# Second FFN's down projection multiplied as integers: eight products per tile and a scaled sum on VectorE

## The chip, the cores and the metric

The kernel runs on one core of a Trainium2 chip. The metric is the device time of one execution in microseconds (us); before the change it is 2791.31 us, the median of three runs (2790.16 to 2792.41).

The core has a matrix engine (TensorE, PE), a vector engine (VectorE, DVE), an engine for activation functions (ScalarE, ACT), a general one (GpSimd, POOL) and one that here only issues transfers (SyncE, SP). Matrix products land in PSUM, eight banks of 128 x 512 floats; everything else lives in SBUF.

## The reference, cut to what matters

Two layers on two batches of 512 tokens with 512 channels. Layer 0 is a Mamba2 scan and an FFN with ternary weights, layer 1 is an attention and an FFN with int4 weights. What matters is the last one. Its weights are integers from -8 to 7, with one float scale for each output row and each group of 128 inputs:

```python
W[o, i] = q[o, i] * s[o, i // 128]
gate = x @ Wg.T ; up = x @ Wu.T          # 512 -> 1792
h = silu(gate) * up                       # 1792 = 14 blocks of 128
y = h @ Wd.T                              # 1792 -> 512
```

For the down projection the scale depends on the output channel and on the block f of 128 hidden values, so y[o] = sum over f of s[o, f] * (sum over i in block f of q[o, i] * h[i]).

## The kernel before, in words

All arrays are kept transposed: channels on the 128 partitions, the 512 tokens in the free dimension. Weights come in tiles of 128 x 512, one DMA each, into a ring of six buffers (`raw`). Precision comes from splitting: a float is written as a high part (rounded to fp32r by a copy) and a low part (the rest), and a product of two floats is made of three matrix products (`split3`, L330): low input times high weight, high input times low weight, high times high. Each is 128 x 128 by 128 x 512. A weight tile has four blocks of 128 columns, so a tile costs 12 products.

In the second FFN (`kind == 1`) a weight tile n passes these stages: SP loads it (`load_tile`, L395) and its row of scales, spread over 128 partitions (L2087, `q_scale`); VectorE multiplies the integers by the scales into `w_f` (`scale_tile`, L1490); ScalarE copies `w_f` into `w_hi` (`make_hi`, L408); POOL subtracts for `w_lo` (`make_lo`, L423); TensorE multiplies. `w_f`, `w_hi` and `w_lo` are rings of three tiles. The first FFN has ternary weights, which are exact in fp32r; there is no low part, a tile costs 8 products, and the scale of an output channel is applied at the end.

The tiles of an FFN are ordered gate 0, up 0, then gate f, up f, down f-1 for f = 1 to 13, then down 13: 42 tiles in 14 stages. Gate f and up f sum over the 512 channels into a bank each (banks `FG + f % 2`, `FU + f % 2`). ScalarE takes silu of the gate bank (`gs`), VectorE multiplies with the up bank (`hf`, L1513), ScalarE copies the high part (`hh`, L1464), VectorE subtracts for the low part (`hl`, L1516). Down f multiplies `hh` and `hl` with block k of its tile into bank `FDN + k`, k = 0 to 3. Over all 14 down tiles the products of a bank are summed in PSUM: only the first clears the bank and only the last ends the sum. Then ScalarE takes silu of the four banks (`gg`, L1478), and VectorE makes `gt` = gg times the mixed input (L1530) and `xo` = gt plus the residual (L1532), which is stored.

Every engine has its own queue, in the order in which its program is written; nothing else orders the work but semaphores. VectorE's queue in stage f is: the scalings of the three tiles that lie three ahead, `hf`, `hl`. In batch 0 VectorE makes the low parts of the next batch's input (`xl`, L504) behind the last stage, ahead of `gt`; TensorE goes on with the next batch's first projections (L332 to L334) and a product for the step sizes (L697). The next batch begins with 16 short convolutions: three taps on VectorE each (L618, target `BT` or `CT`), a first tap and a silu on ScalarE (L608, L777), and between them a chain for the step sizes `dtx` (VectorE L794, L796, ScalarE L735 and others).

## Time and profile before

| | |
|---|---|
| profiled execution, its own time | 2792.17 us |
| its span in the profile | 2790.3 us |
| median of the three runs | 2791.31 us |
| TensorE busy | 2687.1 us, 96% |
| VectorE busy | 1939.3 us, 70% |
| ScalarE busy | 1465.8 us, 53% |
| POOL busy | 1444.3 us, 52% |

The second FFN lies at about 1294 to 1409 us for batch 0 and 2666 to 2781 us for batch 1. A row of the timeline gives the start in us, the length in us, the engine, the line, the operation, what it writes and reads, how many operations are merged in it, and in brackets how long the engine had stood still and what released it. Two operations in a row overlap a little in such records, so the distance between two starts, the pitch, says more than the length. Products on TensorE are pipelined: each is shown with 0.39 us while one starts every 0.23 us.

### The profile page before, as it was taken

What the parts mean: (1) busy time and instruction counts of PE and PEld (TensorE: products, weight loads), DVE (VectorE), ACT (ScalarE), POOL (GpSimd) and SP (SyncE); (2) the same over time, 40 slices, a digit from 0 to 9 for tenths busy, and PEclk for the clock granted to TensorE, in tenths of its full rate; (3) what the DMA queues carried; (4) which work ended last, traced back from release to release, by engine and by line L of the source; (5) the groups of instructions that cost most, each with busy time, mean ns of one, the idle gap of its engine ahead of it and who ended that gap; (6) DMA issues with size and microseconds to landing.
All of it is one profiled execution on the core that took longest, in us unless ns stands there. A gap on an engine that the chain in (4) does not pass through costs nothing.

```text
span 2790.3 us, 42727 instructions
## 1 busy us (share of the span) xinstructions
PE 2687.1 (96%) x15534; PEld 2145.5 (77%) x15534; DVE 1939.3 (70%) x2956; ACT 1465.8 (53%) x2999; POOL 1444.3 (52%) x1046
## 2 busy tenths in 40 slices
PE   6999999999999899999999999999999998999998
PEld 4788888888887678767877888888888786786687
DVE  4899999999993442254478999999999725412534
ACT  5655555555655442284375555555555554324733
POOL 3576666666660234354465666667666403333543
PEclk9999999999999999999999999999999999999999
DMA  3344444444434322213624444444444352222064
GB/s 103 132 148 148 148 148 157 149 149 147 160 120 129 89 83 80 78 48 112 186 86 154 146 165 149 148 145 150 148 148 148 110 151 75 83 81 80 5 173 129
DMA packets 163214, 347.90 MB, mean 125 GB/s; under 512 B 19648, under 2 KB 21440, under 8 KB 162496
## 3 DMA queue, kind: packets, MB, share of 16 engines
q1 hardware_dynamic: 156096, 334.57, 37.7%
q10 hardware_dynamic: 6912, 10.61, 1.1%
...
q14 instruction: 80, 0.66, 0.1%
...
## 4 chain that ended last, share of the span: by engine, by line
PE 83%; DVE 10%; ACT 4%; issue 2%; POOL 0%; DMA 0%; ACTq 0%; DVEq 0%
PE ps L332 15%; PE ps L334 15%; PE ps L333 15%; PE ps L982 4%; PE ps L1004 4%; PE ps L1006 4%; PE ps L1005 4%; PE ps L970 3%; PE ps L987 3%; PE ps L1393 3%; PE ps L1394 3%; PE ps L958 2%; DVE ps L1182 2%; PE ps L1720 2%; DVE s_tok L1236 2%
## 5 line engine op out<-in xcount | busy, mean ns | idle before, releaser
L427 POOL TENSOR_TENSOR w_lo<-raw,w_hi 128x512 fp32r<-128x512 f32 x576 | 844.7, 1475 | 662.8 <-ACT w_hi L420 662.4
L420 ACT ACTIVATE w_hi<-raw 128x512 fp32r<-128x512 f32 (+1 forms) x660 | 412.7, 627 | 521.3 <-PE ps L334 280.4
L332 PE MATMUL ps<-xl,w_hi 128*128 128x512 f32 x1472 | 597.8, 406 | 16.6 <-DVE xl L504 6.4
L334 PE MATMUL ps<-xh,w_hi 128*128 128x512 f32 x1472 | 577.3, 392 | 0.0
L333 PE MATMUL ps<-xh,w_lo 128*128 128x512 f32 x1472 | 575.7, 391 | 0.0
L1182 DVE TENSOR_TENSOR_SCAN ps<-eL,ident 128x512 f32<-128x512 f32 x256 | 458.4, 1791 | 0.5
L1091 ACT ACTIVATE Xd<-Xk,to_end 128x64 f32<-128x64 f32 x768 | 222.0, 338 | 355.7 <-DVE Xk L1174 355.7
L1294 POOL TENSOR_TENSOR yacc<-yacc,ysq 128x512 f32<-128x512 f32 x112 | 145.0, 1295 | 433.0 <-ACT ysq L1110 433.0
L332 PEld LDWEIGHTS ps<-xl,w_hi 128*128 128x128 f32 x1472 | 277.9, 189 | 80.8 <-issue 11.6
L334 PEld LDWEIGHTS ps<-xh,w_hi 128*128 128x128 f32 x1472 | 277.5, 189 | 62.3
L333 PEld LDWEIGHTS ps<-xh,w_lo 128*128 128x128 f32 x1472 | 278.5, 189 | 56.6 <-issue 3.0
L1206 DVE SCALAR_TENSOR_TENSOR hs<-ps,jp,hs 128x509 f32<-128x509 f32 (+2 forms) x384 | 285.8, 744 | 41.5 <-ACT hs L1069 33.7
L1285 POOL TENSOR_TENSOR Ce<-CT,eC 128x768 f32<-128x768 f32 x128 | 235.9, 1843 | 0.0
L1004 PE MATMUL ps<-w_hi,yl 128*128 128x512 f32 x512 | 215.1, 420 | 2.3 <-DVE yl L1196 2.3
L1006 PE MATMUL ps<-w_hi,yh 128*128 128x512 f32 x512 | 202.2, 395 | 0.0
L1005 PE MATMUL ps<-w_lo,yh 128*128 128x512 f32 x512 | 201.9, 394 | 0.0
L982 PE MATMUL ps<-Mm,Xk 128*64 128x128 f32 x2048 | 186.1, 280 | 9.0 <-DVE Ss L1219 9.0
L1190 DVE TENSOR_TENSOR Mm<-ps,GT 128x512 f32<-128x512 f32 x256 | 175.6, 686 | 4.4
L427 POOL TENSOR_TENSOR w_lo<-w_f,w_hi 128x512 fp32r<-128x512 f32 x84 | 112.6, 1342 | 118.6 <-ACT w_hi L420 118.5
L982 PEld LDWEIGHTS ps<-Mm,Xk 128*64 128x64 f32 x2048 | 120.4, 137 | 55.9 <-issue 55.9
L332 PE MATMUL ps<-q1l,w_hi 128*128 128x512 f32 x384 | 158.9, 414 | 0.0
L987 PE MATMUL ps<-Ce,Ss 128*64 128x128 f32 x1536 | 152.0, 275 | 0.0
...
## 6 DMA issues: line engine op xcount, KB each, us to landing
...
eL<-step_decay SPq DMA_DIRECT2D x128, 512.0 KB, 4.2
eC<-chunk_decay SPq DMA_DIRECT2D x128, 384.0 KB, 4.6
...
```

Source lines behind the costliest of these rows:

```text
L332: pe.matmul(out, hi, xlo, start=first, stop=False)
L333: pe.matmul(out, lo, xhi, start=False, stop=False)
L334: return pe.matmul(out, hi, xhi, start=False, stop=last)
L420: act.activation(m.w_hi[:, n % RING, :], src, ACT.Copy).then_inc(s.hi_ready, 1)
L427: pool.tensor_tensor(m.w_lo[:, n % RING, :], src, m.w_hi[:, n % RING, :].bitcast(F32), ALU.subtract).then_inc(s.lo_ready, 1)
L982: mm = pe.matmul(out, m.Xk[:, c, r, :], m.Mm[:, k % 2, r, c * P:(c + 1) * P], start=True, stop=c == 0)
L1004: pe.matmul(out, m.yl[:, k % 2, cols], hi, start=t == 0, stop=False)
L1005: pe.matmul(out, m.yh[:, k % 2, cols], lo, start=False, stop=False)
L1006: mm = pe.matmul(out, m.yh[:, k % 2, cols], hi, start=False, stop=t == NT - 1)
L1182: dve.tensor_tensor_scan(m.ps[:, LB, :], m.eL[:, k % 2, r * T:(r + 1) * T], m.ident4[:, :], 0.0, ALU.mult, ALU.add).then_inc(s.scanned, 1)
L1206: dve.scalar_tensor_tensor(m.hs[:, k % 2, 3 - tap:T], m.ps[:, HB, 0:T - (3 - tap)], tile_param(m, o, tap, k), m.hs[:, k % 2, 3 - tap:T], A ...
L1285: pool.tensor_tensor(m.Ce[:, k % 2, :, :], m.CT[:, k % NT, P:T].unsqueeze(1).to_broadcast([P, 2, LATER]), m.eC[:, k % 4, :, :], ALU.mult). ...
```

## The change

The integers from -8 to 7 are exact in fp32r too. The down tiles are now multiplied as they are: no scaling on VectorE, no low part on POOL, and 8 products instead of 12. Since the scale differs from block f to block f, the products of two down tiles may not be summed in PSUM. Each down tile overwrites the four banks, and VectorE multiplies each bank by a column of scales (one value per partition, in `fs`) and adds it to a sum in SBUF (`fx`, which is free there). TensorE waits before each bank until VectorE has read it (`down_acc`), VectorE waits until it is written (`down_mm`, for the last bank `w_used`). The additions for tile f-2 stand in VectorE's queue in stage f, after the scalings and before `hf`. Those for down 12 stand behind the last stage, those for down 13 behind `xl` of the next batch. ScalarE's last silu reads `fx`.

The scales' rows are now only those of gate and up, and their ring has four buffers instead of six; SP waits for `w_scaled` before it refills one. A raw buffer behind a down tile is free once its high part is made. `fs` grows by 56 columns.

```diff
+def scaled_number(n):
+    i = n - BASE_FFN1
+    return i - max(0, (i - 2) // 3)
+
+def down_tile(n):
+    i = n - BASE_FFN1
+    return i == N_FFN - 1 or (i >= 4 and i % 3 == 1)
+
+def exact(n):
+    return ternary(n) or (int4(n) and down_tile(n))
...
 def load_tile(sp, m, s, at, n, src):
-    if n >= RAW and ternary(n - RAW):
+    if n >= RAW and exact(n - RAW):
         sp.wait_ge(s.hi_ready, at.tiles + (n - RAW + 1))
...
 def make_hi(act, m, s, at, n):
     act.wait_ge(s.w_used, at.tiles + (n + 1))
-    if int4(n):
-        act.wait_ge(s.w_scaled, at.scaled + (n - BASE_FFN1 + 1))
+    if int4(n) and not down_tile(n):
+        act.wait_ge(s.w_scaled, at.scaled + (scaled_number(n) + 1))
         src = m.w_f[:, n % RING, :]
     else:
         act.wait_ge(s.w_loaded[n % RAW], (at.rounds + (n // RAW + 1)) * 16)
         src = m.raw[:, n % RAW, :]
-        if ternary(n):
+        if exact(n):
             src = src.bitcast(I32)
...
         for k in range(KX):
-            mm = ffn_times(pe, m, kind, n, m.ps[:, FDN + k, :], k, m.hh[:, parity, :], m.hl[:, parity, :], f == 0, f == MF - 1)
+            if kind == 0:
+                mm = ffn_times(pe, m, 0, n, m.ps[:, FDN + k, :], k, m.hh[:, parity, :], m.hl[:, parity, :], f == 0, f == MF - 1)
+            else:
+                if f:
+                    pe.wait_ge(s.down_acc, o.d + ((f - 1) * KX + k + 1))
+                mm = ffn_times(pe, m, 0, n, m.ps[:, FDN + k, :], k, m.hh[:, parity, :], m.hl[:, parity, :], True, True)
+                if k < KX - 1:
+                    mm.then_inc(s.down_mm, 1)
         mm.then_inc(s.w_used, 1)
...
     act.wait_ge(s.w_used, o.at.tiles + (o.base + N_FFN + RING))
     for k in range(KX):
-        act.activation(m.gg[:, k, :], m.ps[:, FDN + k, :], ACT.Silu,
+        if kind == 1:
+            act.wait_ge(s.down_acc, o.d + ((MF - 1) * KX + k + 1))
+        act.activation(m.gg[:, k, :], m.ps[:, FDN + k, :] if kind == 0 else m.fx[:, k, :], ACT.Silu,
...
 def ffn_dve(dve, m, s, b, kind):
+    def add_down(o, f):
+        for k in range(KX):
+            if k < KX - 1:
+                dve.wait_ge(s.down_mm, o.b * MF * (KX - 1) + (f * (KX - 1) + k + 1))
+            else:
+                dve.wait_ge(s.w_used, o.at.tiles + (o.base + (first_tile(f + 1) + 2 if f < MF - 1 else N_FFN - 1) + 1 + RING))
+            scale = m.fs[:, 2 * MF + KX + f * KX + k:2 * MF + KX + f * KX + k + 1]
+            if f == 0:
+                ins = dve.tensor_scalar(m.fx[:, k, :], m.ps[:, FDN + k, :], scale, None, ALU.mult)
+            else:
+                dve.wait_ge(s.down_acc, o.d + ((f - 1) * KX + k + 1))
+                ins = dve.scalar_tensor_tensor(m.fx[:, k, :], m.ps[:, FDN + k, :], scale, m.fx[:, k, :], ALU.mult, ALU.add)
+            ins.then_inc(s.down_acc, 1)
 
     def stage(o, f, col):
         n = o.base + first_tile(f)
         if kind == 1:
             for k in range(2 if f == 0 else 3):
-                if n + RING + k < o.base + N_FFN:
+                if n + RING + k < o.base + N_FFN and not down_tile(n + RING + k):
                     scale_tile(dve, m, s, o.at, n + RING + k)
+            if f >= 2:
+                add_down(o, f - 2)
...
-    run_stages(dve, b, kind, stage)
-    if kind == 1 and b + 1 < NB:
-        for k in range(KX):
-            low_part(dve, m, s, b + 1, 0, k)
+    o = run_stages(dve, b, kind, stage)
+    if kind == 1:
+        add_down(o, MF - 2)
+        if b + 1 < NB:
+            for k in range(KX):
+                low_part(dve, m, s, b + 1, 0, k)
+        add_down(o, MF - 1)
...
+def load_scales(sp, m, s, at, g):
+    if g >= QRING:
+        sp.wait_ge(s.w_scaled, at.scaled + (g - QRING + 1))
+    sp.dma_start(m.q_scale[:, g % QRING, :], m.A["q_scales"][g:g + 1, :].to_broadcast([P, 512])
+                 ).then_inc(s.q_loaded[g % QRING], 16)
```

VectorE's queue in one steady stage of the second FFN, before:

```order
L1497 TENSOR_TENSOR w_f<-raw,q_scale 128x512 [waits lo_ready,q_loaded3,w_loaded3]
L1497 TENSOR_TENSOR w_f<-raw,q_scale 128x512 [waits lo_ready,q_loaded4,w_loaded4]
L1513 SCALAR_TENSOR_TENSOR hf<-ps,gs 128x512 [waits ff_hh,w_used,ff_gs]
L1516 TENSOR_TENSOR hl<-hf,hh 128x512 [waits ff_hh]
L1497 TENSOR_TENSOR w_f<-raw,q_scale 128x512 [waits lo_ready,q_loaded5,w_loaded5]
```

and a steady stage now (line numbers of the changed kernel: L1533 is the scaling, L1550 the addition, L1565 hf, L1568 hl):

```order
L1533 TENSOR_TENSOR w_f<-raw,q_scale 128x512 [waits lo_ready,q_loaded2,w_loaded2]
L1533 TENSOR_TENSOR w_f<-raw,q_scale 128x512 [waits lo_ready,q_loaded3,w_loaded3]
L1550 SCALAR_TENSOR_TENSOR fx<-ps,fs,fx 128x512 [waits down_acc,down_mm] x3
L1550 SCALAR_TENSOR_TENSOR fx<-ps,fs,fx 128x512 [waits down_acc,w_used]
L1565 SCALAR_TENSOR_TENSOR hf<-ps,gs 128x512 [waits ff_hh,w_used,ff_gs]
L1568 TENSOR_TENSOR hl<-hf,hh 128x512 [waits ff_hh]
```

Two scalings are left of three, and four additions stand between them and hf.

VectorE's queue from the last stage of batch 0 on, before:

```order
L1513 SCALAR_TENSOR_TENSOR hf<-ps,gs 128x512 [waits ff_hh,w_used,ff_gs]
L1516 TENSOR_TENSOR hl<-hf,hh 128x512 [waits ff_hh]
L504 TENSOR_TENSOR xl<-xn,xh 128x512 [waits ln_xh] x4
L1530 TENSOR_TENSOR gt<-gg,s 128x512 [waits fo_g]
L1532 TENSOR_TENSOR xo<-gt,sT 128x512 [waits fo_gt]
```

and now (L530 is xl, L1585 gt, L1587 xo):

```order
L1565 SCALAR_TENSOR_TENSOR hf<-ps,gs 128x512 [waits ff_hh,w_used,ff_gs]
L1568 TENSOR_TENSOR hl<-hf,hh 128x512 [waits ff_hh]
L1550 SCALAR_TENSOR_TENSOR fx<-ps,fs,fx 128x512 [waits down_acc,down_mm] x3
L1550 SCALAR_TENSOR_TENSOR fx<-ps,fs,fx 128x512 [waits down_acc,w_used]
L530 TENSOR_TENSOR xl<-xn,xh 128x512 [waits ln_xh] x4
L1550 SCALAR_TENSOR_TENSOR fx<-ps,fs,fx 128x512 [waits down_acc,down_mm] x3
L1550 SCALAR_TENSOR_TENSOR fx<-ps,fs,fx 128x512 [waits down_acc,w_used]
L1585 TENSOR_TENSOR gt<-gg,s 128x512 [waits fo_g]
L1587 TENSOR_TENSOR xo<-gt,sT 128x512 [waits fo_gt]
```

Four additions come ahead of xl and four between xl and gt.

TensorE's queue in a down tile now (L1420 and L1421 are the two products of a block, L336 begins the next gate tile):

```order
L1420 MATMUL ps<-hl,w_hi 128x512 [waits down_acc,hi_ready,ff_hl]
L1421 MATMUL ps<-hh,w_hi 128x512
L1420 MATMUL ps<-hl,w_hi 128x512 [waits down_acc]
L1421 MATMUL ps<-hh,w_hi 128x512
L1420 MATMUL ps<-hl,w_hi 128x512 [waits down_acc]
L1421 MATMUL ps<-hh,w_hi 128x512
L1420 MATMUL ps<-hl,w_hi 128x512 [waits down_acc]
L1421 MATMUL ps<-hh,w_hi 128x512
L336 MATMUL ps<-xl,w_hi 128x512 [waits lo_ready,ff_h]
```

Before, it had twelve products (L332 to L334) and one wait, for `lo_ready` and `ff_hl`, at its start; now each block waits for the addition of the tile before.

## Rows read from the trace of the kernel before

**Rows 1.** The page: the chain by engine, and one group of weight loads.

```profile
PE 83%; DVE 10%; ACT 4%; issue 2%; POOL 0%; DMA 0%; ACTq 0%; DVEq 0%
...
L333 PEld LDWEIGHTS ps<-xh,w_lo 128*128 128x128 f32 x1472 | 278.5, 189 | 56.6 <-issue 3.0
```

**Rows 2.** Busy time by window, second FFN, batch 0.

```profile
core 0: us, PE busy (x) PEld busy (x) DVE busy (x) ACT busy (x) POOL busy (x), PEclk, DMA share, GB/s
1310.00:1400.00 90.00, 90.00 (x394) 73.72 (x393) 41.20 (x56) 33.19 (x55) 43.87 (x34) 1.00 0.64 188
```

**Rows 3.** Timeline of TensorE: a down tile, the gate tile behind it, the next down tile.

```profile
1313.14 0.40 PE L332 MATMUL ps<-hl,w_hi 128*128 128x512 f32 x1
...
1315.90 0.40 PE L332 MATMUL ps<-xl,w_hi 128*128 128x512 f32 x1
...
1321.39 0.40 PE L332 MATMUL ps<-hl,w_hi 128*128 128x512 f32 x1
```

**Rows 4.** Timeline of VectorE, the same stage.

```profile
1321.65 0.69 DVE L1513 SCALAR_TENSOR_TENSOR hf<-ps,gs 128x512 f32<-128x512 f32 x1 [2.58 <-PE ps L334]
1323.04 1.10 DVE L1516 TENSOR_TENSOR hl<-hf,hh 128x512 fp32r<-128x512 f32 x1 [0.70 <-ACT hh L1464]
1324.07 1.28 DVE L1497 TENSOR_TENSOR w_f<-raw,q_scale 128x512 f32<-128x512 int32 x2
1326.63 0.69 DVE L1497 TENSOR_TENSOR w_f<-raw,q_scale 128x512 f32<-128x512 int32 x1 [1.28 <-POOL w_lo L427]
```

**Rows 5.** Timeline of TensorE in the first FFN: two down tiles and a gate tile.

```profile
901.00 0.40 PE L1393 MATMUL ps<-hl,w_hi 128*128 128x512 f32 x1
...
906.48 0.40 PE L1393 MATMUL ps<-hl,w_hi 128*128 128x512 f32 x1
...
908.33 0.39 PE L1393 MATMUL ps<-xl,w_hi 128*128 128x512 f32 x1
```

**Rows 6.** Timelines of VectorE and POOL: L618, a low part of POOL, L1160.

```profile
1428.13 4.54 DVE L618 SCALAR_TENSOR_TENSOR BT<-ps,bcp,BT 128x509 f32<-128x509 f32 x6 [1.62 <-ACT BT L608]
...
1430.37 1.50 POOL L835 TENSOR_SCALAR dtx<-dtx 128x512 f32<-128x512 f32 x1
...
1602.41 0.75 DVE L1160 SCALAR_TENSOR_TENSOR ps<-hs,jp,ps 128x512 f32<-128x512 f32 x1
1603.06 0.68 DVE L1174 TENSOR_TENSOR Xk<-ps,dtt 128x512 f32<-128x512 f32 x1
```

**Rows 7.** Durations of hl: shortest, median, longest, in ns.

```profile
L1516 DVE TENSOR_TENSOR hl<-hf,hh x56: 691/694/1528, 856.2 to 2777.4; 128x512 fp32r<-128x512 f32 x56
```

**Rows 8.** Timeline of TensorE where batch 0 ends.

```profile
1403.92 0.40 PE L332 MATMUL ps<-hl,w_hi 128*128 128x512 f32 x1
...
1409.43 0.40 PE L332 MATMUL ps<-xl,w_hi 128*128 128x512 f32 x1
...
1412.21 3.60 PE L697 MATMUL ps<-xn,dtw 128*128 128x512 f32 x8
```

**Rows 9.** Timelines of TensorE and POOL: first down tile and the low parts.

```profile
1304.88 0.40 PE L332 MATMUL ps<-hl,w_hi 128*128 128x512 f32 x1
...
1305.61 4.51 POOL L427 TENSOR_TENSOR w_lo<-w_f,w_hi 128x512 fp32r<-128x512 f32 x3 [1.96 <-ACT w_hi L420]
```

**Rows 10.** Timeline of VectorE behind the second FFN of batch 0.

```profile
1410.80 0.68 DVE L1530 TENSOR_TENSOR gt<-gg,s 128x512 f32<-128x512 f32 x1
...
1423.38 0.91 DVE L796 SCALAR_TENSOR_TENSOR dtx<-dtx 128x512 f32<-128x512 f32 x1
```

**Rows 11.** Timeline of ScalarE, the operation that needs L796.

```profile
1424.34 0.63 ACT L735 ACTIVATE dtx<-dtx 128x512 f32<-128x512 f32 x1
```

**Rows 12.** The chain that ended last, in order of time, batch 1's start.

```profile
1418.33 0.24 PE ps L334
1418.59 0.63 ACT w_hi L420
```

**Rows 13.** Busy time by window, batch 1's start (columns as in rows 2).

```profile
1420.00:1440.00 20.00, 16.33 (x69) 12.43 (x68) 13.77 (x20) 19.17 (x26) 12.37 (x10) 1.00 0.34 106
```

**Rows 14.** Timelines of TensorE and VectorE where batch 1 ends.

```profile
2775.72 0.40 PE L332 MATMUL ps<-hl,w_hi 128*128 128x512 f32 x1
...
2782.07 0.69 DVE L1530 TENSOR_TENSOR gt<-gg,s 128x512 f32<-128x512 f32 x1 [4.01 <-ACT gg L1478]
```

More of the change, by code:

```diff
@@ L52 @@
 RAW = 6
+QRING = 4
 N_BC = 2 * G
@@ L64 @@
 N_ALL = BASE_FFN1 + N_FFN
-N_LO = N_ALL - N_FFN
+N_SCALED = 2 * MF
+N_LO = BASE_FFN1 - N_FFN + N_SCALED
 LATER = T - P
-assert N_ALL % RAW == 0 and N_J % RAW == 0 and (3 * 2) % RAW == 0
+assert N_SCALED % QRING == 0 and N_ALL % RAW == 0 and N_J % RAW == 0 and (3 * 2) % RAW == 0
 N_CONSTANTS = 7
@@ L100, in place_memory @@
     m.unused = sb("unused", [P, 4 * NB * NJ])
-    m.fs = sb("fs", [P, 2 * MF + KX])
+    m.fs = sb("fs", [P, 2 * MF + KX + KX * MF])
     m.raw = sb("raw", [P, RAW, 512])
@@ L257, in place_semaphores @@
     s.ff_hl = sem("ff_hl")
+    s.down_mm = sem("down_mm")
+    s.down_acc = sem("down_acc")
     s.sel_ready = sem("sel_ready")
@@ L320, in place_semaphores @@
     s.ec_loaded = [ctx.enter_context(nc.semaphore(f"ec_loaded{i}")) for i in range(4)]
-    s.q_loaded = [ctx.enter_context(nc.semaphore(f"q_loaded{i}")) for i in range(RAW)]
+    s.q_loaded = [ctx.enter_context(nc.semaphore(f"q_loaded{i}")) for i in range(QRING)]
     s.w_loaded = [ctx.enter_context(nc.semaphore(f"w_loaded{i}")) for i in range(RAW)]
@@ L351, in __init__ @@
         self.los = number(eng, b * N_LO + j * per)
-        self.scaled = number(eng, b * N_FFN + j * per)
-        self.q_rounds = number(eng, b * (N_FFN // RAW) + j * (per // RAW))
+        self.scaled = number(eng, b * N_SCALED)
+        self.q_rounds = number(eng, b * (N_SCALED // QRING))
 def lo_number(n):
@@ L395, in load_tile @@
 def load_tile(sp, m, s, at, n, src):
-    if n >= RAW and ternary(n - RAW):
+    if n >= RAW and exact(n - RAW):
         sp.wait_ge(s.hi_ready, at.tiles + (n - RAW + 1))
-    else:
-        sp.wait_ge(s.lo_ready, at.los + ((n - RAW if n < RAW else lo_number(n - RAW)) + RAW + 1))
+    elif n >= RAW:
+        sp.wait_ge(s.lo_ready, at.los + (lo_number(n - RAW) + RAW + 1))
+    elif at.tiles and exact(n + N_ALL - RAW):
+        sp.wait_ge(s.hi_ready, at.tiles + (n - RAW + 1))
+    elif at.tiles:
+        sp.wait_ge(s.lo_ready, at.los + (lo_number(n + N_ALL - RAW) - N_LO + RAW + 1))
     raw = m.raw[:, n % RAW, :]
@@ L431, in tile_split @@
 def tile_split(pe, s, at, n):
-    if ternary(n):
+    if exact(n):
         pe.wait_ge(s.hi_ready, at.tiles + (n + 1))
@@ L1374, in __init__ @@
         self.h = number(eng, (b * 2 + kind) * MF + i * 2)
+        self.d = number(eng, b * MF * KX)
         self.i = i
@@ L1490, in scale_tile @@
 def scale_tile(dve, m, s, at, n):
-    k = n - BASE_FFN1
+    k = scaled_number(n)
     dve.wait_ge(s.w_loaded[n % RAW], (at.rounds + (n // RAW + 1)) * 16)
-    dve.wait_ge(s.q_loaded[k % RAW], (at.q_rounds + (k // RAW + 1)) * 16)
+    dve.wait_ge(s.q_loaded[k % QRING], (at.q_rounds + (k // QRING + 1)) * 16)
     if k >= RING:
         dve.wait_ge(s.lo_ready, at.los + (lo_number(n - RING) + RAW + 1))
-    dve.tensor_tensor(m.w_f[:, n % RING, :], m.raw[:, n % RAW, :].bitcast(I32), m.q_scale[:, k % RAW, :],
+    dve.tensor_tensor(m.w_f[:, n % RING, :], m.raw[:, n % RAW, :].bitcast(I32), m.q_scale[:, k % QRING, :],
                       ALU.mult).then_inc(s.w_scaled, 1)
 def ffn_dve(dve, m, s, b, kind):
+    def add_down(o, f):
[11 more added lines that the diff above has]
+            ins.then_inc(s.down_acc, 1)
     def stage(o, f, col):
@@ L1544, in stage @@
         for k in range(2 if f == 0 else 3):
-            if n + RING + k < o.base + N_FFN:
+            if n + RING + k < o.base + N_FFN and not down_tile(n + RING + k):
                 make_lo(pool, m, s, o.at, n + RING + k)
@@ L2078, in ffn_loads @@
         sp.wait_ge(s.q_final, (b + 1) * NF + 1)
-        for k in range(RAW):
-            sp.dma_start(m.q_scale[:, k, :], m.A["q_scales"][k:k + 1, :].to_broadcast([P, 512])
-                         ).then_inc(s.q_loaded[k], 16)
-    for k in range(RAW):
-        load_tile(sp, m, s, at, base + k, m.A["wi1"][k] if kind else source(m, base + k))
-    for k in range(RAW, N_FFN):
-        load_tile(sp, m, s, at, base + k, m.A["wi1"][k] if kind else source(m, base + k))
-        if kind == 1:
-            sp.dma_start(m.q_scale[:, k % RAW, :], m.A["q_scales"][k:k + 1, :].to_broadcast([P, 512])
-                         ).then_inc(s.q_loaded[k % RAW], 16)
+        for k in range(QRING):
+            load_scales(sp, m, s, at, k)
+    for k in range(N_FFN):
+        n = base + k
+        load_tile(sp, m, s, at, n, m.A["wi1"][k] if kind else source(m, n))
+        if kind == 1 and k >= QRING and not down_tile(n) and scaled_number(n) >= QRING:
+            load_scales(sp, m, s, at, scaled_number(n))
+def load_scales(sp, m, s, at, g):
[3 more added lines that the diff above has]
+                 ).then_inc(s.q_loaded[g % QRING], 16)
 def program(nc, A):
@@ L2244, in layout @@
         a[f"wi{kind}"] = in_order(gt, ut, dn)
-    fs = [g["L0_ffn_gate_s"].reshape(MF, P).T, g["L0_ffn_up_s"].reshape(MF, P).T, g["L0_ffn_down_s"].reshape(KX, P).T]
+    down = g["L1_ffn_down_s"].reshape(KX, P, MF).transpose(1, 2, 0).reshape(P, MF * KX)
+    fs = [g["L0_ffn_gate_s"].reshape(MF, P).T, g["L0_ffn_up_s"].reshape(MF, P).T, g["L0_ffn_down_s"].reshape(KX, P).T, down]
     a["fs"] = np.concatenate(fs, 1)
     sc = [g[k].reshape(MF, P, KX).transpose(0, 2, 1).reshape(MF, 512) for k in ("L1_ffn_gate_s", "L1_ffn_up_s")]
-    a["q_scales"] = in_order(sc[0], sc[1], g["L1_ffn_down_s"].T)
+    a["q_scales"] = np.stack(sc, 1).reshape(N_SCALED, 512)
     a.update(attention_arrays(g))
```

4 lines of the change are left out of this document (3 added, 1 removed).

## The prediction

> **What bounds the kernel now.** I read the page first, its chain that ended last [rows 1]: TensorE is 83% of it, VectorE 10%. Then the window of the changed stage [rows 2]: from 1310 to 1400 us TensorE is busy all the time at a granted clock of 1.00 (its 2.4 GHz level), VectorE 41.20 us, ScalarE 33.19 and POOL 43.87 of the 90. So there the length of TensorE's queue is the time. Batch 1 has the same tiles. Then the timelines of one period of that stage: the starts on TensorE [rows 3] and all of VectorE [rows 4]. A period (gate tile, up tile, down tile, 36 products) runs from 1313.14 to 1321.39, 8.25 us, 0.229 us a product; the down tile's 12 products take 1315.90 - 1313.14 = 2.76 us.
>
> **The change, in the steady periods.** Four products of each down tile go. Nothing has to be extrapolated for this: the first FFN has the same 8 products a down tile already, and its down tile takes 908.33 - 906.48 = 1.85 us, its period of 24 products 906.48 - 901.00 = 5.48 us, 0.228 us each [rows 5]. So a period falls by 2.76 - 1.85 = 0.91 us, to 7.34 us, if TensorE still sets it.
>
> VectorE's load in a period, from the start of hf [rows 4]: hf 0.69, 0.70 until ScalarE's hh, hl until the first scaling starts (1324.07 - 1323.04 = 1.03), then two scalings at a pitch of 0.60 (1.28 for two of 0.68): 3.62 us. The third scaling and its 1.28 us wait for POOL go. The four additions are not in the trace, but their form is: L618 reads a bank, a scalar column and its own target in SBUF. Six of it take 4.54 us, 0.76 each, and these wait for one another; the same form with no such wait (L1160) lets the next operation start after 1603.06 - 1602.41 = 0.65 us [rows 6]. The new ones lie in different quarters of fx and wait only for results a period old, so I take 0.66; bounds are 0.60 (the scaling's pitch) and 1.53 (the longest hl, while POOL works) [rows 7]. Sum 3.62 + 2.64 = 6.26 us of 7.34, 1.1 us to spare. At 0.76 it is 6.66, still under. VectorE may also run late without TensorE noticing: hl is needed only a whole gate and up tile later (24 products, 5.5 us).
>
> The rest of a period costs nothing. ScalarE loses no operation and gains none (the high part is read from raw in place of w_f); it is busy 37% of the window [rows 2], 3.0 us of a period, so 0.91 us less is covered. POOL drops a third of its low parts. SP issues five loads a period where it issued six, and each new wait of it for w_scaled is for a scaling two periods back, which the wait of the tile load before it already implies. The extra wait per bank on TensorE is for an addition finished about 1 us earlier (VectorE ends bank 0 at 3.62 + 0.75 = 4.4 us after hf, TensorE comes back to it at 7.3). TensorE waits per block in the first tile of the next batch too, four waits for xl: 1409.43 to 1412.21, 2.78 us for 12 products, with no gap [rows 8], so a wait that is already met costs nothing.
>
> Twelve periods of each batch shorten: 12 x 0.91 = 10.9 us before the last up tile ends. From this, in batch 0 only, about 0.3 us is lost: the third gate tile now comes up before its low part is there. TensorE would reach it at 1304.88 + 1.85 = 1306.73, and POOL starts its low part at 1305.61, three in 4.51 us [rows 9], so it lands near 1307.0.
>
> **The two ends, where the additions are not hidden.** I count from the first product of the second last down tile, t = 0 (1403.92 and 2775.72). hf starts 0.26 after t = 0 (1321.65 - 1321.39, [rows 3, 4]) and hl, with no low part beside it here, ends at 0.26 + 0.69 + 0.70 + 0.69 = 2.34. VectorE then adds up the tile before last (bank 0 done at 3.0, the last at 5.0) and TensorE may overwrite bank k only then: it could start the last tile at 2.4, with its hl; it starts it at 3.1 instead and, at VectorE's pitch, ends it at 5.5. So both last tiles together take what they took before (24 products, 1409.43 - 1403.92 = 5.51 us, [rows 8]): the 1.82 us expected from them are lost.
>
> Batch 0: xl for the next batch now comes after these additions, at 4.9 to 7.4 us instead of right behind hl, so TensorE starts the next batch's first tile 0.15 us late. Then come four more additions, until 10.0 us. ScalarE's gg and VectorE's gt follow: gt began at 1410.80, t = 6.88 [rows 10]; it now begins at 9.95, 3.1 us later. Is that hidden? After gt and xo VectorE does the convolutions' taps (BT, L618) and z and nab (L794, L796), which end at 1423.38 + 0.91 = 1424.29, and ScalarE's L735 starts at 1424.34 [rows 10, 11], right behind. In the chain of waits the path leaves TensorE at 1418.59 for ScalarE [rows 12], and in 1420 to 1440 ScalarE is busy 19.17 of 20 us, TensorE 16.33 [rows 13]. So what reaches L735 late goes through whole. Cost 3.1 us. Bounds: 0 if that stretch has slack which I do not see, 5 if the two groups of additions (2.6 us each) are both in full on the path.
>
> Batch 1: no xl. The last additions end at 4.9 + 2.7 = 7.6 us, gt starts at 7.55 instead of 2782.07 - 2775.72 = 6.35 [rows 14]; the eight operations after it and the store stay. Cost 1.2 us; bounds 0.8 and 2.0 (additions at 0.61 and at 0.76).
>
> **Sum.** 2 x 10.9 - 0.3 - 3.1 - 1.2 = 17.2 us, against the profiled execution's 2792.17 us (2790.3 in its span, 1.9 around it): 2775.0. The median of the runs shown is 2791.31, 0.86 less, so 2774.1 us; I say 2774.
>
> **A rule that speaks against this.** In the rows, hl (both inputs in SBUF) takes 1.10 us when a low part of POOL overlaps it and 0.69 at the least [rows 4, 7]; L618, with one tensor in PSUM and one in SBUF, keeps 0.76 a piece between 1428.13 and 1432.67 although POOL works from 1430.37 to 1431.87 [rows 6]. The Trainium skill, "SBUF — State Buffer", section "Who interferes with whom", says that a VectorE instruction with two SBUF inputs contends with a GpSimd instruction that reads SBUF and that one with at most one does not. The additions read fx and the scalar column fs, both in SBUF; if the column counted as an input, they would be held and the sum would be rival A's 2781. L618 reads such a column too (bcp) and is not, so the trace sides with the reading that it does not count.
>
> **Rivals.**
> A. The additions are held by POOL. Each period has a low part (1.29 us) in the stretch where they run. Held once: 6.26 + 1.29 = 7.55 us a period, 0.21 above 7.34, over 24 periods 5.0 us, plus up to 1.3 at each end: about 2781. Against it: L618 as above.
> B. The seam between the batches is worth something else. If the stretch behind L735 takes up the 3.1 us, 2771; at its upper bound of 5, 2776. For slack: VectorE idles 1.62 us before a group of L618 [rows 6]. Against: ScalarE, the one in the chain, does not.
> C. The waits per bank break up TensorE's stream. With a whole weight load (0.19 us, [rows 1]) exposed at each of the 104 waits, 19.8 us: 2794, no change; with half of it 2784. Against: the four waits for xl in 2.78 us [rows 8].
> D. Slower: VectorE becomes the bound. Decides when 3.62 + 4a > 8.25, a = 1.16 us an addition. At 1.53 (hl's longest) the period is 9.7 us: 24 x 1.5 = 36 us more than before, and 12 additions at the ends at 0.9 more each, 10: near 2837. Against: no operation of this form in the trace is above 0.76.
> E. It does not do what it says: TensorE is not what sets the period, say the loads are. DMA was at 0.64 of its time [rows 2] and moves less now. Then 2792 plus the ends' 4.3: 2796.
>
> **Chances.** The forecast with its own range 2771.5 to 2777: 0.70. A 0.08. B 0.12 in its two directions. C 0.05, three parts of five in its 2784 form. D 0.03. E 0.02. A measurement of this kernel can tell about 0.2%, 5.6 us. Faster by more: forecast, A, B and C's smaller form, 0.93. Same: C's larger form and part of E, 0.03. Slower: D and the rest, 0.04. The range 2770 to 2781 leaves out C, D, E, half of A and a rest of the forecast, together under 0.2.
>
> **What would show it.** hf every 7.33 to 7.35 us in the steady periods; TensorE busy all the time there; eight products per down tile at 0.23 us with no gap at a bank; the additions at 0.75 us each and a pitch near 0.66; VectorE busy near 70% there. At t = 1.85 in the last period TensorE stands still for about 1.2 us. gt starts 3.1 us later from t = 0 in batch 0 and 1.2 in batch 1, L735 3.1 us later. What would make it wrong: additions over 0.93 us (then 3.62 + 4a passes 7.34), gaps before each bank, or L735 late by much more or less.

## The result, and the profile after

The changed kernel takes 2774.58 us (median of four runs, 2771.75 to 2775.42), the kernel before 2791.86 us in the same comparison (four runs, 2790.16 to 2793.00). The ratio is 0.9937 with a 95% interval of 0.9920 to 0.9954. The forecast was 2774, its range 2770 to 2781. The executions profiled have spans of 2772.5 and 2790.3 us, 17.8 apart; the prediction's sum was 17.2.

The page of the kernel after, its line on the engines and the chain by engine (before: [rows 1]):

```profile
PE 2662.7 (96%) x15422; PEld 2123.5 (77%) x15422; DVE 1990.8 (72%) x3040; ACT 1465.7 (53%) x2999; POOL 1404.6 (51%) x1018
...
PE 81%; DVE 11%; ACT 4%; issue 2%; POOL 0%; DMA 0%; ACTq 0%; DVEq 0%
```

TensorE's share of the chain fell by two points and VectorE's rose by one: products were taken off the path, and some additions came onto it. Where, the timelines show.

**The steady periods.** Busy time by window in the second FFN of batch 0, kernel after (columns as in [rows 2]), then one whole period of VectorE there, which answers to [rows 4]:

```profile
1310.00:1380.00 70.00, 70.00 (x309) 57.62 (x308) 54.12 (x78) 29.41 (x49) 25.14 (x20) 1.00 0.62 184
...
1327.70 0.69 DVE L1565 SCALAR_TENSOR_TENSOR hf<-ps,gs 128x512 f32<-128x512 f32 x1 [0.98 <-issue]
1329.10 1.09 DVE L1568 TENSOR_TENSOR hl<-hf,hh 128x512 fp32r<-128x512 f32 x1 [0.70 <-ACT hh L1498]
1330.11 1.28 DVE L1533 TENSOR_TENSOR w_f<-raw,q_scale 128x512 f32<-128x512 int32 x2
1331.32 2.71 DVE L1550 SCALAR_TENSOR_TENSOR fx<-ps,fs,fx 128x512 f32<-128x512 f32 x4
1335.00 0.69 DVE L1565 SCALAR_TENSOR_TENSOR hf<-ps,gs 128x512 f32<-128x512 f32 x1 [0.98 <-issue]
...
1332.93 1.30 POOL L453 TENSOR_TENSOR w_lo<-w_f,w_hi 128x512 fp32r<-128x512 f32 x1 [3.29 <-ACT w_hi L446]
```

TensorE is busy for the whole 70 us at a granted clock of 1.00. hf comes every 1335.00 - 1327.70 = 7.30 us, where it came every 8.25. VectorE has 54.12 of 70 us, 77%, and stands idle for 0.98 us before each hf: it is not the bound. The last row is a low part of POOL that falls beside the additions. The durations of all the additions with two tensors (shortest, median, longest, in ns):

```profile
L1550 DVE SCALAR_TENSOR_TENSOR fx<-ps,fs,fx x104: 730/734/743, 1316.7 to 2763.6; 128x512 f32<-128x512 f32 x104
```

No addition of the 104 is over 743 ns. A low part of POOL overlaps 44 of them, 22 over their whole length, and the longest of those 22 took 740 ns.

**The last two down tiles.** TensorE's timeline in batch 0 (t = 0 is 1393.14, as 1403.92 was in [rows 8]), the first tile's beginning and end and the last tile's beginning:

```profile
1393.14 0.40 PE L1420 MATMUL ps<-hl,w_hi 128*128 128x512 f32 x1
...
1394.76 0.39 PE L1421 MATMUL ps<-hh,w_hi 128*128 128x512 f32 x1
1396.29 0.47 PE L1420 MATMUL ps<-hl,w_hi 128*128 128x512 f32 x1 [1.14 <-DVE fx L1550]
...
1396.85 0.51 PE L1420 MATMUL ps<-hl,w_hi 128*128 128x512 f32 x1
...
1397.51 0.50 PE L1420 MATMUL ps<-hl,w_hi 128*128 128x512 f32 x1
```

Three things stand in these rows. The last tile starts at t = 3.15, not 1.85, released by an addition; before it TensorE stands still for 1.14 us; and then each bank starts 0.66 us behind the one before it (1396.85, 1397.51), at VectorE's pitch and not at TensorE's.

**The seam.** VectorE in batch 0 from there on, then POOL and ScalarE:

```profile
1395.40 2.72 DVE L1550 SCALAR_TENSOR_TENSOR fx<-ps,fs,fx 128x512 f32<-128x512 f32 x4
1398.04 2.72 DVE L530 TENSOR_TENSOR xl<-xn,xh 128x512 fp32r<-128x512 f32 x4
1400.68 2.71 DVE L1550 SCALAR_TENSOR_TENSOR fx<-ps,fs,fx 128x512 f32<-128x512 f32 x4
1403.32 0.68 DVE L1585 TENSOR_TENSOR gt<-gg,s 128x512 f32<-128x512 f32 x1
...
1405.36 1.67 DVE L1587 TENSOR_TENSOR xo<-gt,sT 128x512 f32<-128x512 f32 x1
...
1408.27 1.78 DVE L1585 TENSOR_TENSOR gt<-gg,s 128x512 f32<-128x512 f32 x1
1410.09 1.66 DVE L1587 TENSOR_TENSOR xo<-gt,sT 128x512 f32<-128x512 f32 x1
1411.68 4.53 DVE L644 SCALAR_TENSOR_TENSOR BT<-ps,bcp,BT 128x509 f32<-128x509 f32 x6
...
1404.66 1.82 POOL L453 TENSOR_TENSOR w_lo<-raw,w_hi 128x512 fp32r<-128x512 f32 x1 [6.26 <-ACT w_hi L446]
1406.42 1.81 POOL L848 MEMSET s_tok<- 128x2048 f32 x1
1408.20 3.00 POOL L453 TENSOR_TENSOR w_lo<-raw,w_hi 128x512 fp32r<-128x512 f32 x2
...
1417.62 0.63 ACT L761 ACTIVATE dtx<-dtx 128x512 f32<-128x512 f32 x1 [0.49 <-DVE dtx L822]
```

gt starts at t = 10.18, 3.3 us later than before (6.88). ScalarE's L761 (L735 before) starts at t = 24.48, and there the delay is 4.06 us (20.42 before, [rows 11]): 0.8 us more. It comes in gt and xo, which are eight operations of 0.68 or 0.69 us when nothing holds them. These eight operations take 1411.68 - 1403.32 = 8.36 us. Before, they began at 1410.80 [rows 10] and the taps came behind them (VectorE, kernel before):

```profile
1418.15 1.52 DVE L618 SCALAR_TENSOR_TENSOR BT<-ps,bcp,BT 128x509 f32<-128x509 f32 x2
```

That was 1418.15 - 1410.80 = 7.35 us. After, three of the eight take 1.66 to 1.78 us in place of 0.69, and these three lie beside POOL's three low parts. The two that have only the memset of s_tok beside them (gt from 1406.95, xo from 1407.66) are not long.

**Batch 1's end**, VectorE (before: [rows 14]), with t = 0 at 2756.69:

```profile
2758.96 5.35 DVE L1550 SCALAR_TENSOR_TENSOR fx<-ps,fs,fx 128x512 f32<-128x512 f32 x8
2764.23 0.68 DVE L1585 TENSOR_TENSOR gt<-gg,s 128x512 f32<-128x512 f32 x1
```

Eight additions in one row, and gt at t = 7.54, 1.2 us later than before (6.35). From t = 0 to the span's end it is 15.8 us, and it was 14.6.

### The profile page after: what moved, and what is told of

Read it like the earlier page. It is cut to its first block, busy times and chain, and to the rows that moved or that the text cites. A ratio compares the mean times of both kernels' runs of the same rounds, so it can differ in the third digit from the quotient of the medians.

```text
span 2772.5 us, 42609 instructions
## 1 busy us (share of the span) xinstructions
PE 2662.7 (96%) x15422; PEld 2123.5 (77%) x15422; DVE 1990.8 (72%) x3040; ACT 1465.7 (53%) x2999; POOL 1404.6 (51%) x1018
## 4 chain that ended last, share of the span: by engine, by line
PE 81%; DVE 11%; ACT 4%; issue 2%; POOL 0%; DMA 0%; ACTq 0%; DVEq 0%
PE ps L336 14%; PE ps L338 14%; PE ps L337 14%; PE ps L1008 4%; PE ps L1030 4%; PE ps L1032 4%; PE ps L1031 4%; PE ps L1420 3%; PE ps L1421 3%; PE ps L996 3%; PE ps L1013 3%; PE ps L984 2%; DVE ps L1208 2%; PE ps L1775 2%; DVE s_tok L1262 2%
## 5 line engine op out<-in xcount | busy, mean ns | idle before, releaser
L446 ACT ACTIVATE w_hi<-raw 128x512 fp32r<-128x512 f32 (+1 forms) x688 | 430.3, 627 | 533.3 <-PE ps L338 283.0
L336 PE MATMUL ps<-xl,w_hi 128*128 128x512 f32 x1472 | 598.1, 406 | 19.9 <-DVE BT L644 8.6
L338 PE MATMUL ps<-xh,w_hi 128*128 128x512 f32 x1472 | 578.0, 393 | 0.0
L337 PE MATMUL ps<-xh,w_lo 128*128 128x512 f32 x1472 | 576.5, 392 | 0.0
L336 PEld LDWEIGHTS ps<-xl,w_hi 128*128 128x128 f32 x1472 | 278.3, 189 | 85.3 <-DVE BT L644 12.3
L338 PEld LDWEIGHTS ps<-xh,w_hi 128*128 128x128 f32 x1472 | 277.7, 189 | 61.4
L337 PEld LDWEIGHTS ps<-xh,w_lo 128*128 128x128 f32 x1472 | 278.8, 189 | 56.0 <-issue 3.0
L336 PE MATMUL ps<-q1l,w_hi 128*128 128x512 f32 x384 | 159.3, 415 | 0.0
L338 PE MATMUL ps<-q1h,w_hi 128*128 128x512 f32 x384 | 152.1, 396 | 0.0
L337 PE MATMUL ps<-q1h,w_lo 128*128 128x512 f32 x384 | 152.0, 396 | 0.0
```

The source lines that it names most:

```text
L336: pe.matmul(out, hi, xlo, start=first, stop=False)
L337: pe.matmul(out, lo, xhi, start=False, stop=False)
L338: return pe.matmul(out, hi, xhi, start=False, stop=last)
L446: act.activation(m.w_hi[:, n % RING, :], src, ACT.Copy).then_inc(s.hi_ready, 1)
```

## The experiments

Each was timed against the kernel before on the same chip, in four to ten executions; where only one execution was timed, the text says so. The edits are against the changed kernel. Landmarks t count from the first product of the second last down tile, as in the prediction.

**How much room VectorE has.** One, two or four more additions of the same form per tile, in tiles 1 to 11 of each batch (n in the edit stands for 1, 2 or 4), into a tile that nobody reads there:

```diff
             scale = m.fs[:, 2 * MF + KX + f * KX + k:2 * MF + KX + f * KX + k + 1]
+            if 0 < f < MF - 2 and k < n:
+                dve.scalar_tensor_tensor(m.gt[:, k, :], m.ps[:, FDN + k, :], scale, m.fx[:, k, :], ALU.mult, ALU.add)
```

> The changed kernel with one more VectorE operation of the addition's form (bank times column plus fx, written to a spare tile) ahead of the first addition of a tile, in 22 of the 24 steady periods. My theory: TensorE sets the period of 7.30 us and VectorE stands still for 0.98 us of it; one operation more at a pitch of 0.66 us fits, so no change, 2774 to 2776 us, hf still every 7.30 us. Rival (VectorE's load already touches the path): 22 x 0.66 = 14.5 us more, 2789.

> The same with two more operations. My theory: 1.32 us against 0.98 to spare, the period becomes 6.32 + 1.32 = 7.64 us, 0.34 more; 22 x 0.34 = 7.5 us, less a lead of up to 2 us that VectorE may use up first: 2779 to 2783 us. Rival (TensorE's queue covers far more than the idle time shown): 2775. Rival (VectorE sets it already): 2803.

> The same with four more operations, as if each addition cost twice as much, 1.32 us. This is rival D of the prediction made true: above 1.16 us an addition the kernel should be slower than before the change. My theory: the period is 6.32 + 2.64 = 8.96 us, 1.66 more; 22 x 1.66 = 36.5 us: about 2809 to 2811 us, against 2791.9 of the kernel before. Rival (the engines overlap more than I think): below 2792.

Measured: with one, 2775.02 us (ratio to the kernel before 0.9937); with two, 2773.84 (0.9934, interval 0.9918 to 0.9951); with four, 2797.55 (1.0020, interval 1.0010 to 1.0029). One more was free, as expected. Two more were also free, which I had not expected, and four cost 23 us and not 35. VectorE's timeline says why. With two more:

```profile
1327.68 0.68 DVE L1567 SCALAR_TENSOR_TENSOR hf<-ps,gs 128x512 f32<-128x512 f32 x1
1329.05 0.85 DVE L1570 TENSOR_TENSOR hl<-hf,hh 128x512 fp32r<-128x512 f32 x1 [0.70 <-ACT hh L1498]
...
1334.98 0.68 DVE L1567 SCALAR_TENSOR_TENSOR hf<-ps,gs 128x512 f32<-128x512 f32 x1
```

The idle time before hf is gone, the period is 7.30 still, and hl takes 0.85 us in place of 1.09. With four more, VectorE, then the window of 90 us, then TensorE:

```profile
1329.72 0.68 DVE L1567 SCALAR_TENSOR_TENSOR hf<-ps,gs 128x512 f32<-128x512 f32 x1
1331.10 0.69 DVE L1570 TENSOR_TENSOR hl<-hf,hh 128x512 fp32r<-128x512 f32 x1 [0.70 <-ACT hh L1498]
...
1310.00:1400.00 90.00, 84.23 (x347) 63.30 (x346) 82.01 (x127) 31.68 (x55) 28.40 (x22) 1.00 0.51 155
...
1329.86 0.50 PE L1420 MATMUL ps<-hl,w_hi 128*128 128x512 f32 x1 [0.59 <-DVE fx L1552]
```

hl takes 0.69 us here, no longer held at all. When VectorE runs later against TensorE, hl slides out of POOL's low part, and 0.4 us of what I had counted as load disappears. The load that cannot be pressed together is from hf to hl 1.38, hl 0.61, two scalings 1.20, together 3.19 us, and 0.66 for each addition. Six additions make 7.15, under 7.30; eight make 8.47, and the period measured is 8.46. TensorE then waits for additions, VectorE is busy for 82 us of 90, and the kernel is 0.2% slower than the one before. The prediction's slow rival is a real mechanism, and it takes over somewhere between two and four more additions per tile.

**Is the gain the four products?** Every down tile gets its 12 products back, on the same unscaled values, and the additions stay as they are. There is no low part to multiply with, so the high input's product is made twice (in the trace, `hh` with `w_hi` in L337 and in L338; the expectation names the low input's) and the output is off by that:

```diff
-                mm = ffn_times(pe, m, 0, n, m.ps[:, FDN + k, :], k, m.hh[:, parity, :], m.hl[:, parity, :], True, True)
+                hi, _ = w_part(m, n, k)
+                mm = split3(pe, m.ps[:, FDN + k, :], hi, hi, m.hh[:, parity, :], m.hl[:, parity, :], True, True)
```

> The changed kernel with 12 products in each down tile of the second FFN again (the low input's product is made twice, so its output is off by that part); scaling, low parts and additions as changed. Separates the gain from what the additions cost. My theory: TensorE bound, a period of 8.2 us again, 24 x 0.91 = 21.8 us more, and at the two ends up to 1 us each since the last tiles are longer: 2796 to 2799 us, which is 4 to 7 us above the kernel before and is the price of the additions at the ends. Rival (the gain came from VectorE's or POOL's or DMA's lighter load, not from the products): close to 2775. Rival (the additions cost nothing): 2792.

Measured: 2798.77 us (2797.77 to 2800.49), 24.2 above the changed kernel; ratio to the kernel before 1.0026 (1.0016 to 1.0035). The period is 8.25 us again. VectorE's, POOL's and the DMA's lighter load has stayed, and it gives nothing back: the products are the whole gain in the steady periods. 6.5 us are left over the kernel before. The landmarks put 5.3 of them down to the additions at the seam (L761 at t = 24.49, 4.07 us late) and at batch 1's end (15.8 us, 1.2 more). The other 1.2 us are not explained; the interval of the ratio is wider than that.

**The order of xl and the first group of additions in batch 0.** xl goes ahead of both groups:

```diff
-        add_down(o, MF - 2)
         if b + 1 < NB:
             for k in range(KX):
                 low_part(dve, m, s, b + 1, 0, k)
+        add_down(o, MF - 2)
         add_down(o, MF - 1)
```

> Batch 0's end alone is changed: VectorE makes the four xl parts of the next batch ahead of the additions for tile 12 instead of behind them. TensorE can then start the last down tile only 2.6 us later and the next batch's first tile as well. My theory: the seam is set by VectorE's sum of work up to gt and the taps, which is the same in either order, so 2774 to 2776 us. Rival (TensorE's start of the next batch sets the seam): 2.6 us more, 2777.

Measured: 2777.49 us (2776.67 to 2777.92), 2.9 more than the changed kernel. My theory fell, and the rival's size was right; its mechanism is only a part of it. VectorE first, then TensorE's timeline, and under it the window from 1400 to 1405, where the figure behind POOL's busy time, 0.50, is the granted clock:

```profile
1395.94 3.68 DVE L530 TENSOR_TENSOR xl<-xn,xh 128x512 fp32r<-128x512 f32 x3 [0.27 <-ACT xh L525]
1399.54 5.43 DVE L1550 SCALAR_TENSOR_TENSOR fx<-ps,fs,fx 128x512 f32<-128x512 f32 x8
1404.89 0.69 DVE L1585 TENSOR_TENSOR gt<-gg,s 128x512 f32<-128x512 f32 x1
...
1415.21 2.31 DVE L644 SCALAR_TENSOR_TENSOR BT<-ps,bcp,BT 128x509 f32<-128x509 f32 x3 [0.65 <-ACT BT L634]
...
1400.43 0.76 PE L1420 MATMUL ps<-hl,w_hi 128*128 128x512 f32 x1 [5.69 <-DVE fx L1550]
1400.99 0.63 PE L1421 MATMUL ps<-hh,w_hi 128*128 128x512 f32 x1
1401.42 0.63 PE L1420 MATMUL ps<-hl,w_hi 128*128 128x512 f32 x1
...
1400.00:1405.00 5.00, 4.57 (x11) 3.63 (x12) 5.00 (x9) 0.78 (x2) 0.00 (x0) 0.50 0.11 38
```

TensorE stands still for 5.69 us, where it stood 1.14, and then comes back at a granted clock of 0.50, the 1.2 GHz level, with a product every 0.43 us. But that is not what makes gt late. gt starts at t = 12.16 (10.18 in the changed kernel), right behind eight additions that follow one another without a gap, 5.35 us for 8. The 2.0 us lie before them: VectorE's sum of work is not the same in either order, since close behind hl three of xl lie beside POOL's low parts (1395.47 to 1398.47) and take 3.68 us where four took 2.72, and xl waits 0.27 us for ScalarE. TensorE's lateness shows behind gt: the next batch's first tile starts at t = 11.24 in place of 5.96, and the taps wait 0.65 us for ScalarE's BT, whose products come late (the last row of VectorE). L822 then meets a low part and takes 1.34 us in place of 0.69. Of the eight gt and xo only two are long here, which gives 1.0 us back, and L761 starts at t = 26.89 (24.48), 2.4 us late in all.

In the changed kernel, after a wait of 1.14 us at the same place, the window behind it has a clock of 1.00:

```profile
1396.00:1401.00 5.00, 4.52 (x17) 2.81 (x18) 5.00 (x9) 1.88 (x4) 2.40 (x2) 1.00 0.35 108
```

What I had missed is that the first group of additions does two things: it lets TensorE go on, and it keeps xl off POOL's low parts.

**What the two ends cost.** Neither of the last two down tiles is added up (both groups are missing from the output), and the waits for them go as well:

```diff
-        add_down(o, MF - 2)
...
-        add_down(o, MF - 1)
```

> The additions for the last two down tiles are left out in both batches (those two tiles are missing in the output), and TensorE does not wait for them. It prices both ends at once. My theory: gt comes where it came before the change or earlier: 3.1 to 4.0 us less in batch 0, 1.2 us less in batch 1 and up to 1.8 us more there since the last tiles' products now end sooner: 2767 to 2770 us. Rival (the ends are hidden elsewhere): 2774.

Measured: 2769.46 us (2768.13 to 2770.73), ratio 0.9922, 5.1 less than the changed kernel. gt is back at t = 6.88 as before the change, L761 at 20.18, 4.3 earlier than in the changed kernel, and batch 1's end is 2.3 us shorter. So the delay of gt does reach L761 in full, with the 1.0 us of gt and xo on top. That makes 6.6 us in this profile, more than the 5.1 by the medians; 1.4 of it is lost again in this profile by a dip of the clock, which is taken up below with the second profile of the kernel before.

**Can the old ending be kept?** The last two down tiles are scaled ahead and multiplied with 12 products, both into the same banks, and one group of four plain additions follows. Its core:

```diff
-    return i == N_FFN - 1 or (i >= 4 and i % 3 == 1)
+    return 4 <= i < N_FFN - 2 and i % 3 == 1
...
+            elif f == MF - 1:
+                dve.wait_ge(s.down_acc, o.d + ((MF - 3) * KX + k + 1))
+                ins = dve.tensor_tensor(m.fx[:, k, :], m.ps[:, FDN + k, :], m.fx[:, k, :], ALU.add)
...
-        add_down(o, MF - 2)
```

> A version meant to beat both: the last two down tiles (12 and 13) are scaled first and take 12 products each as before the change, and are summed in PSUM, so VectorE has only one group of four plain additions at an end instead of two of scaled ones, and TensorE need not wait for one between them. ScalarE's last silu waits only for these. The scale ring has six buffers. My theory: TensorE ends as before (24 products where 16 with a wait took as long); four additions less on VectorE's path, 2.7 us in batch 0 and about 1.1 us in batch 1: 2770 to 2771.5 us. Rival (the seam's cost comes from elsewhere, such as POOL and VectorE getting into each other's way): 2774.

Measured: 2772.92 us (2771.92 to 2774.02, five runs), ratio 0.9934 (0.9922 to 0.9947): 1.7 under the changed kernel, which is not clear by the time alone. In the trace batch 1's end takes 14.6 us, as it did before the change. But in batch 0 L761 comes at t = 23.58, only 0.9 earlier. Its VectorE:

```profile
1396.68 3.74 DVE L530 TENSOR_TENSOR xl<-xn,xh 128x512 fp32r<-128x512 f32 x3 [0.27 <-ACT xh L525]
1400.35 2.47 DVE L1553 TENSOR_TENSOR fx<-ps,fx 128x512 f32<-128x512 f32 x4
```

Three of xl take 3.74 us, where four took 2.72 in the changed kernel: without the first group of additions they lie beside POOL's low parts again, as in the fifth experiment.

**What a second profile of the kernel before shows.** No edit:

> The kernel before once more, for a second profile of it. In its first profile the granted clock is 0.91 from 1440 to 1460 us, in the changed kernel's 1.00, and 1.4 us of the way from the seam to the scan went there. If that is chance, this profile shows another value in that stretch; if it hangs on the kernel, 0.91 again.

Measured, one execution: 2793.23 us. Its landmarks from t = 0 are those of the first profile to within 0.03 us up to t = 46.56. Then VectorE's second decay operation of the scan (L1182) starts at t = 81.20, where it was 82.61. The windows of t = 36 to 56 in the two profiles of this one kernel, the first profile's first:

```profile
1439.90:1459.90 20.00, 17.39 (x80) 13.89 (x79) 17.96 (x21) 14.86 (x23) 14.54 (x12) 0.91 0.22 67
```

```profile
1442.30:1462.30 20.00, 17.29 (x87) 13.45 (x86) 17.96 (x21) 15.29 (x24) 14.57 (x12) 1.00 0.20 67
```

The granted clock was 0.91 in one execution and 1.00 in the other, of the same instructions. That is worth 1.4 us and is not the change's doing. The other traces bear it out: from L761 (L735) to this landmark it is 60.8 us in the seven profiles where the clock of t = 36 to 56 is 1.00, and 62.1 to 62.2 us in the six where it is 0.91 or 0.95 (the first of the kernel before, four more additions, xl first, no end sums, the old ending, and POOL held below). What makes the clock dip in one execution and not in another, these runs do not show.

In the changed kernel the same landmark stands at 85.23. Against the first profile its delay would be 2.6 us, which looks as if a third of the seam's cost had been given back. Against the second one it is 4.03, the 4.06 of L761 gone through whole.

**What stretches gt and xo.** Three low parts of POOL at the seam become memsets of the same tile, and are missing from the output:

```diff
-        make_lo(pool, m, s, at, i + RING)
+        if b == 1 and i < 2:
+            pool.wait_ge(s.hi_ready, at.tiles + (i + RING + 1))
+            pool.memset(m.w_lo[:, i % RING, :].bitcast(F32), 0.0).then_inc(s.lo_ready, 1)
+        else:
+            make_lo(pool, m, s, at, i + RING)
...
+                    if b == 1 and n == 2:
+                        pool.wait_ge(s.hi_ready, at.tiles + (n + 1))
+                        pool.memset(m.w_lo[:, n % RING, :].bitcast(F32), 0.0).then_inc(s.lo_ready, 1)
```

> Three low parts of POOL at the seam between the batches (the third, fourth and fifth tile of batch 1) are replaced by a memset of the same tile, so that POOL reads nothing in SBUF while VectorE does gt and xo; those low parts are missing from the output. In the changed kernel gt and xo (8 operations) take 8.36 us, from t = 10.18 to 18.54, and three of them take 1.66 to 1.78 us in place of 0.69. Theory: POOL's low parts hold them. Then the 8 take about 5.3 us (4 pairs at 0.71 + 0.61), the taps start at t = 15.5, ScalarE's L761 at 21.4. Rival: the stretch comes from somewhere else (a wait for gg, a write of POOL as much as a read): the 8 stay at 7.3 to 8.4 us.

The other experiment holds POOL back instead:

```diff
+    if b == 1:
+        pool.wait_ge(s.fo_x, 2 * KX)
     for i in range(N_BC):
         make_lo(pool, m, s, at, i + RING)
```

> The same low parts stay, but in batch 1 POOL waits for the last xo before it does the fourth and fifth tile's. Theory: of the three stretched operations one is left (beside the third tile's low part, at t = 12.2 to 14.0), the 8 take about 6.3 us, the taps start at t = 16.5 and L761 at 22.4, 2.1 us earlier than in the changed kernel, and the whole comes out about 2 us shorter. Rival: TensorE, which needs the fourth tile's low part next, gets it later, and L761 comes under 0.5 us earlier or the next tiles lose what it gained.

Measured, one execution each. With memsets, VectorE's last operation of that group and the one behind it, and a memset of POOL:

```profile
1406.67 0.69 DVE L1591 TENSOR_TENSOR xo<-gt,sT 128x512 f32<-128x512 f32 x1
1407.28 4.54 DVE L644 SCALAR_TENSOR_TENSOR BT<-ps,bcp,BT 128x509 f32<-128x509 f32 x6
...
1405.52 0.53 POOL L892 MEMSET w_lo<- 128x512 f32 x1
```

None of the eight is over 0.69 us. They take 5.30 us in all (t = 10.18 to 15.48) and L761 starts at 21.44; 5.3 and 21.4 had been expected. The whole took 2769.95 us, 4.6 less than the changed kernel, of which 1.3 had been gained ahead of the edit (t = 0 at 1391.80). With POOL held, one of the eight stays long:

```profile
1406.60 1.67 DVE L1589 TENSOR_TENSOR xo<-gt,sT 128x512 f32<-128x512 f32 x1
...
1405.90 1.82 POOL L453 TENSOR_TENSOR w_lo<-raw,w_hi 128x512 fp32r<-128x512 f32 x1 [6.25 <-ACT w_hi L446]
...
1411.00 2.53 POOL L453 TENSOR_TENSOR w_lo<-raw,w_hi 128x512 fp32r<-128x512 f32 x2 [1.53 <-DVE xo L1589]
```

The eight take 6.28 us, and L761 starts at 22.41 (22.4 expected). Each low part beside gt and xo costs about 1.0 us, and the stretch is contention with an operation of POOL that reads SBUF. A memset, which only writes, costs nothing there. With POOL held the kernel as a whole did not come out shorter in that one execution (2775.22 us, where about 2 us less than the changed kernel had been expected): t = 0 itself stood 1.24 us later than in the changed kernel, ahead of the edit, and the clock was 0.91 from t = 36 to 56, the dip that cost 1.4 us above.

**The two together.** The old ending of the seventh experiment, with POOL held:

> The version with the last two tiles of each FFN scaled ahead as in the kernel before, with POOL held as in the run before this one. Theory: the gains add up: 2772.9 less 2 = 2771 us, ratio to the kernel before 0.9926. Rival: nothing more than the 2772.9 of the version without the hold.

Measured: 2769.64 us (2768.54 to 2770.99, five runs), ratio to the kernel before 0.9922 (0.9909 to 0.9936). L761 starts at t = 21.51, 3.0 earlier than in the changed kernel, and batch 1's end takes 14.6 us. It is 4.9 us under the changed kernel, and it is the fastest complete version of this study. That distance is the difference of two medians, each taken against the kernel before in its own comparison. The version without the hold is 3.3 us slower, where the hold is worth 2.1 at L761; its profile has the dip of the clock and this one has not, which may be the rest.

## Why the prediction was right, and which of its terms were mis-sized

The mechanism was right: TensorE sets the steady periods, VectorE's additions hide in them, and they show at the seam and at the end. Several sizes were off.

**Steady periods: right, a little too small.** The period went from 8.25 to 7.30 us, and 7.34 was forecast. The step took the down tile's saving from the first FFN, 0.91 us [rows 5]. The other 0.04 is in the gate tile, by the starts on TensorE: before, it took a little longer than an up tile, 2.77 us against 2.72, and after it takes 2.73. Twenty-four periods save 22.8 us in place of 21.8. The twelve-product experiment shows that nothing else is in this term.

**VectorE's load: the verdict right, the number wrong.** I had 3.62 us without the additions, but 0.42 of it was hl held by POOL, and that part gives way: the load is 3.19. The additions' 0.66 us each was right to 0.01. VectorE was busy 77% of the steady stretch, where near 70% was named. So an addition could cost (7.30 - 3.19) / 4 = 1.03 us before TensorE noticed, where I wrote 0.93, and (8.25 - 3.19) / 4 = 1.27 before the period was as long as before the change, where I wrote 1.16.

**The third gate tile: over-sized.** TensorE in the kernel after, first and last product shown of the first down tile, and the gate tile behind it:

```profile
1305.41 0.40 PE L1420 MATMUL ps<-hl,w_hi 128*128 128x512 f32 x1
...
1307.04 0.39 PE L1421 MATMUL ps<-hh,w_hi 128*128 128x512 f32 x1
1307.30 0.47 PE L336 MATMUL ps<-xl,w_hi 128*128 128x512 f32 x1
1307.60 0.39 PE L337 MATMUL ps<-xh,w_lo 128*128 128x512 f32 x1
```

The gate tile starts 0.26 us behind the last product and its second product 0.30 behind its first, against 0.23 in the stream: 0.1 us lost, where I had 0.3. The stage's first t = 0 agrees: it came 10.78 us earlier (1393.14 for 1403.92), with the first down tile 0.53 later (1305.41, [rows 9]), which makes 11.3 of the 11.4 that twelve periods give.

**The last two tiles: right.** Start of the last one at t = 3.15 (3.1 forecast), TensorE still for 1.14 us (1.2), banks at VectorE's pitch. The next batch's first tile started 0.45 us late (t = 5.96 for 5.51), where 0.15 was forecast; neither stands in the sum.

**The seam: mechanism right, size wrong.** This is the term that was mis-sized: "Cost 3.1 us" measured 4.06 at L735/L761. gt was 3.3 us later in place of 3.1. Behind it gt and xo, which I had taken as a block that only moves, grew by 1.01, and L822 gave 0.2 back (0.69 us for the 0.91 in [rows 10]). gt and xo moved by 3.3 us, and POOL's first two low parts with them, but the third came only 0.95 us later (t = 16.33 for 15.38). So the group has three low parts beside it where it had two, and the ninth and tenth experiments show that low parts beside it are what stretches it. That the delay goes through whole was right: 4.03 us at the scan.

**Batch 1's end: right.** 1.2 us measured at the span's end, 1.2 forecast.

**The sum.** 22.8 - 0.1 - 4.06 - 1.2 is 17.4 us, forecast 17.2, measured 17.3 by the medians. Two misses of 1.0 us, of opposite sign, stand behind this nearness; neither was in the other's reckoning, so that much of it is luck. So is the clock: the first profile of the kernel before had the dip worth 1.4 us and that of the changed kernel had not, which brought the two spans 17.8 us apart. From one t = 0 to the next, the changed kernel gained 6.92 us on the second profile of the kernel before (1370.48 to 1363.56), while 11.4 - 4.06 makes 7.3. The last 0.4 us are lost in batch 1's attention, between t = 1005 and 1127, in steps of about 0.17 us, where the change touches no code; the cause stays open.

**The rivals.** A, additions held by POOL, is out: 743 ns is the longest of 104. The additions, with one tensor in PSUM and one in SBUF, are not held, so the scalar column does not count; gt, xo, xl and hl, with two inputs in SBUF, are held, and only while POOL reads. The rule weighed in the prediction, in the Trainium skill, "SBUF — State Buffer", section "Who interferes with whom", says that a VectorE instruction with two SBUF inputs contends with a GpSimd instruction that reads SBUF and not with one that only writes it. These rows agree with it on both sides. B was right in its upper direction, as a part of the truth: the seam cost 4.06, between 3.1 and its bound of 5. C is out: met waits show no gap in eight products at 0.23 us. D did not happen but was made to happen with four more additions. E is out: TensorE is busy all the time in the steady periods, and 12 products brought the old period back with the lighter loads kept.
